# First columns' group of the base projection between the turned tiles, experts chosen in two batches, row statistics and loads spread

### What is the reference?

```python
def reference(x, up_w, gate_w, local_point, local_approx_output, fuse_weight, discount_factor,
              ffn_gate_w, ffn_up_w, ffn_down_w, W_base, b_base, W_router, A, B):
    x = x + _layernorm(_L0_attn_ref(_layernorm(x), up_w, gate_w, ...))    # x is 8192 x 4096, f32
    x = x + _layernorm(_L0_ffn_ref(_layernorm(x), W_base, b_base, W_router, A, B))

def _L0_attn_ref(h, ...):                       # S = 1024, F = 9984, 6 power terms
    ...
    return approx_out + ffn_out                 # 7 products of S rows and one of F rows, all to 4096

def _L0_ffn_ref(xf, W_base, b_base, W_router, A, B):      # 8 experts, TOP_K = 2, RANK = 16
    base = xf @ W_base.T + b_base                          # 4096 x 4096
    logits = xf @ W_router.T
    rw, sel = top_k(logits, 2)
    w = einsum('tk,tke->te', softmax(rw), one_hot(sel, 8))
    h = einsum('td,erd->ter', xf, A)
    lora = einsum('ter,te,eor->to', h, w, B) * 2.0
    return base + lora
```

### What does the change do?

- Down product: the statistics of a finished pass go, a quarter each, behind the first four positions of the next pass; the scales and the completed rows of tile 0 go behind positions 4, 5 and 6 of the last pass.
- Change of sweeps: seven half blocks of the second sweep are issued ahead of the first stores of C, five more between the two groups of stores; before it was none ahead and seven between. Each row of C has a semaphore of its own for its store.
- Second layer: the first half of C is read into four buffers where there was one; x of tiles 3 to 7 is loaded from GpSimd's queue, between pairs of loads of the first group of weights; the turned tiles use 2 banks of PSUM where they used 5.
- The first four tiles' base projections (column group 0) stand behind the turned tiles 4, 5 and 6, the experts are chosen for tiles 0 to 3 after the statistics of tile 5 and for tiles 4 to 7 at the end.

```diff
 sync:
-        for idx in range(7, H0[NP]):
+        for idx in range(7, H0[NP] + 7):
             half_block(idx)
         for qp in range(2):
             e.wait_ge(v3, v3n(2 * NP - 1, qp, 6, 1))
             for j in range(4):
                 i = 4 * qp + j
-                e.dma_start(sc_c0[i], C[:, i * 2048:(i + 1) * 2048]).then_inc(c_st[j], 16)
+                e.dma_start(sc_c0[i], C[:, i * 2048:(i + 1) * 2048]).then_inc(c_st[i], 16)
             if qp == 0:
-                for idx in range(H0[NP], H0[NP] + 7):
+                for idx in range(H0[NP] + 7, H0[NP] + 12):
                     half_block(idx)
-        for idx in range(H0[NP] + 7, H0[2 * NP]):
+        for idx in range(H0[NP] + 12, H0[2 * NP]):
...
+        for i in range(7):
+            if i < 6:
+                e.wait_ge(c_ld, 16 * (i + 2))
+                e.wait_ge(v4, 2 * i + (1 if i < 4 else 2))
+                e.dma_start(c0r[C0BUF[i + 2]][:, :], sc_c0[i + 2]).then_inc(c_ld, 16)
+            e.wait_ge(v4, 2 * i + 2)
+            e.dma_start(sc_x1[i], xr[i % 3][:, :]).then_inc(x_st[i % 3], 16)
 gpsimd:
+        for i in range(5):
+            if i == 4:
+                e.wait_ge(v4, 9)
                 e.dma_start(bfl[:, :], b_fl).then_inc(bf_ld, 16)
+            else:
+                e.wait_ge(v4, 2 * i + 2)
+                for q in (2 * i, 2 * i + 1):
+                    e.dma_start(W[0][q][:, :], w_b_p[0, q]).then_inc(w_ld[0][q], 16)
+            e.wait_ge(x_st[i % 3], 16 * (i // 3 + 1))
+            e.wait_ge(a4n, 2 * i + 2)
+            e.wait_ge(v4s, 5 * i + 1)
+            t = TILES[i + 3]
+            e.dma_start(xr[i % 3][:, :], x_in[t * 128:(t + 1) * 128, :]).then_inc(
+                xs_ld[i % 3], 16)
 tensor:
+        for i in range(8):
+            turns(i)
+            e.wait_ge(ra_ld, 16)
+            if i >= 1:
+                router(e, i - 1)
+            if i == 4:
+                base(0, 0)
+            if i == 5:
+                base(0, 1)
+            if i == 6:
+                turn_hw(0)
+                e.wait_ge(bf_ld, 16)
+                low_rank(0, 0)
+                low_rank(0, 1)
+                base(0, 2)
+                low_rank(0, 2)
+                base(0, 3)
+                low_rank(0, 3)
+        router(e, 7)
+        e.wait_ge(a4e, 32)
+        base(0, 4)
+        base(0, 5)
+        turn_hw(1)
+        low_rank(0, 4)
+        low_rank(0, 5)
+        for c, i in ORDER5[6:]:
 vector, down product:
+                    if complete is not None and pos < 4:
+                        if pos == 0:
+                            e.wait_ge(v3, v3n(*complete, 6, 1))
+                        row_stats(*complete, pos)
+                    if g == NG - 1 and qp == 1 and pos == 4:
+                        first_scales(e, 0)
+                    if g == NG - 1 and qp == 1 and pos >= 5:
+                        first_rows(e, 0, pos - 5)
...
-                if last:
-                    e.wait_ge(v3, v3n(g, qp, 6, 1))
-                    row_stats(sweep, g, qp)
-                if g == NG - 1:
-                    first_scales(e, qp)
-                    if qp == 0:
-                        first_rows(e, 0)
+                complete = (g, qp) if last else None
 vector, second layer (behind the statistics of tile i):
+            if i == 5:
+                router_choice(e, 0)
+            if i == 6:
+                turned_rows(e, 0)
+                for n in (0, 1):
+                    evict_base(e, n)
+        for n in (2, 3):
+            evict_base(e, n)
+        router_choice(e, 1)
+        turned_rows(e, 1)
```

More of the change, by code:

```diff
@@ L106, in build_core_program @@
     xr = [at("xr_%d" % i, 122880 + 16384 * i, 4096) for i in range(3)]
-    c0r = at("c0r", 87040, 2048)
+    c0r = [at("c0r%d" % i, o, 2048) for i, o in enumerate((87040, 196608, 32768, 40960))]
     xn = [at("xn_%d" % i, 95232 + 4096 * i, 2048, BF16) for i in range(2)]
@@ L116, in build_core_program @@
     Fr = [at("Fr0", 122880, 4096), at("Fr1", 139264, 4096)]
[L117 to L120, removed]
+    X1r = [at("X1r0", 155648, 4096), at("X1r1", 95232, 4096)]
+    fe = [at("fe%d" % i, (49152, 155648)[i // 4] + 2048 * (i % 4), 512) for i in range(8)]
+    bfl = at("bfl", 87040, 4096, BF16)
+    bias = at("bias", 112128, 512)
     hwT = at("hwT", 208896, 1024, BF16)
     bn5 = [at("bn5a", 211456, 192), at("bn5b", 86016, 192)]
-    rt = at("rt", 87040, 512)
-    hw = at("hw", 89088, 1024, BF16)
+    rt = [at("rt0", 204800, 256), at("rt1", 57344, 256)]
+    hw = [at("hw0", 206848, 512, BF16), at("hw1", 59392, 512, BF16)]
     identb = at("identb", 212224, 128, BF16)
@@ L149, in build_core_program @@
     b_st = [S("block_stored_%d" % i) for i in range(2)]
-    c_st = [S("c0_stored_%d" % i) for i in range(4)]
+    c_st = [S("c0_stored_%d" % i) for i in range(8)]
     c_ld = S("c0_loaded")
+    xs_ld = [S("x_loaded_by_gpsimd_%d" % i) for i in range(3)]
     x_st = [S("x1_stored_%d" % i) for i in range(3)]
@@ L155, in build_core_program @@
     bi_ld = S("bias_loaded")
+    f0_st = [S("f_first_stored_%d" % i) for i in range(4)]
     f_st = [S("f_stored_%d" % i) for i in range(4)]
@@ L279, in n5, with bank5, fe5 @@
         return 8 * c + i if c < 6 else 48 + 2 * i + c - 6
+    def bank5(n):
+        return 3 + n % 2 if n < 8 else (n - 8) % 5
+    def fe5(n):
+        return fe[n if n < 4 else 4 + n % 4]
+    RB = ((2, 0), (2, 1), (2, 2), (5, 0), (6, 0), (6, 1), (6, 2), (7, 0))
+    C0BUF = (0, 1, 0, 1, 0, 1, 2, 3)
     ORDER5 = [(c, i) for c in range(6) for i in range(8)]
@@ L339, in sync @@
                 i = 4 * qp + j
-                e.dma_start(sc_c0[i], C[:, i * 2048:(i + 1) * 2048]).then_inc(c_st[j], 16)
+                e.dma_start(sc_c0[i], C[:, i * 2048:(i + 1) * 2048]).then_inc(c_st[i], 16)
             if qp == 0:
-                for idx in range(H0[NP], H0[NP] + 7):
+                for idx in range(H0[NP] + 7, H0[NP] + 12):
                     half_block(idx)
-        for idx in range(H0[NP] + 7, H0[2 * NP]):
+        for idx in range(H0[NP] + 12, H0[2 * NP]):
             half_block(idx)
-        for i in range(8):
-            t = TILES[i]
[L349 to L367, removed]
@@ new lines, in sync @@
+        e.dma_start(bias[:, :], bb_bc[:, 0:512]).then_inc(bi_ld, 16)
+        e.wait_ge(p3, END3 - 56)
+        for j in range(8):
+            e.wait_ge(c_st[j], 16)
+        e.dma_start(c0r[0][:, :], sc_c0[0]).then_inc(c_ld, 16)
+        for i in range(3):
+            if i < 2:
+                e.wait_ge(p3, END3 - 28)
+            else:
+                e.wait_ge(p3, END3)
+                e.wait_ge(c_ld, 16)
+                e.dma_start(c0r[1][:, :], sc_c0[1]).then_inc(c_ld, 16)
+            t = TILES[i]
+            e.dma_start(xr[i][:, :], x_in[t * 128:(t + 1) * 128, :]).then_inc(x_ld[i], 16)
@@ new lines, in store_f @@
+        def store_f(n):
+            c, i = ORDER5[n]
+            e.wait_ge(v5e, n + 1)
+            e.dma_start(sc_f[i][:, c * 512:(c + 1) * 512], fe5(n)[:, :]).then_inc(
+                (f0_st if n < 4 else f_st)[n % 4], 16)
+        for i in range(7):
[5 more added lines that the diff above has]
+            e.dma_start(sc_x1[i], xr[i % 3][:, :]).then_inc(x_st[i % 3], 16)
@@ L368, in sync @@
+        store_f(0)
+        store_f(1)
         e.wait_ge(v4, 16)
         e.dma_start(sc_x1[7], xr[7 % 3][:, :]).then_inc(x_st[7 % 3], 16)
[L371 to L380, removed]
+        for n in range(2, 48):
+            store_f(n)
+            if n % 8 == 7 and n < 40:
+                e.dma_start(bias[:, :], bb_bc[:, (n // 8 + 1) * 512:(n // 8 + 2) * 512]).then_inc(
@@ L381, in sync @@
                     bi_ld, 16)
         for j in range(4):
-            e.wait_ge(f_st[j], 16 * 12)
+            e.wait_ge(f0_st[j], 16)
+            e.wait_ge(f_st[j], 16 * 11)
         e.wait_ge(v5n, 48)
@@ L392, in sync @@
             if i == 1:
-                e.wait_ge(v5r, 25)
-                e.wait_ge(p5t, 1)
+                e.wait_ge(p4r, 8)
             if i >= 2:
@@ L446, in gpsimd @@
         e.dma_start(wra[:, :], w_ra_p).then_inc(ra_ld, 16)
[L447 to L451, removed]
-                e.dma_start(bfl[:, :], b_fl).then_inc(bf_ld, 16)
-                e.wait_ge(v4, 16)
+        for i in range(5):
+            if i == 4:
+                e.wait_ge(v4, 9)
+                e.dma_start(bfl[:, :], b_fl).then_inc(bf_ld, 16)
+            else:
+                e.wait_ge(v4, 2 * i + 2)
[7 more added lines that the diff above has]
+                xs_ld[i % 3], 16)
+        e.wait_ge(v4, 16)
+        for c in range(1, 8):
             if c >= 2:
@@ L456, in gpsimd @@
             for q in range(8):
+                if c == 1 and q == 4:
+                    e.wait_ge(v5n, 4)
+                    for j in range(4):
+                        e.wait_ge(f0_st[j], 16)
+                if c == 1 and q == 6:
+                    e.wait_ge(v5r, 40)
                 e.dma_start(W[c % 2][q][:, :], w_b_p[c, q]).then_inc(w_ld[c % 2][q], 16)
```

(181 more changed lines are left out.)

### Where does the old version spend its time?

How to read it: one execution, slowest core, us unless ns; L and a number is a source line. 1 busy time by engine, 2 the same in 40 slices (tenths; PEclk the granted TensorE clock), 3 DMA queues, 4 the chain that set the end, 5 groups by cost and what they waited for, 6 DMA issues and landing times.

```text
span 4637.4 us, 56058 instructions; the slowest of 8 cores (4610.4 to 4637.4 us)
## 1 busy us (share of the span) xinstructions
PE 4282.7 (92%) x20024; PEld 1962.8 (42%) x20024; DVE 2257.7 (49%) x3164; ACT 483.0 (10%) x684; POOL 268.0 (6%) x510
## 2 busy tenths in 40 slices
PE   4878999999999999999999999979999998289975
PEld 2333444444444444444444444434444443244432
DVE  6575333333333333333566666666666667532123
ACT  5222111111111111111000000000000000410002
POOL 0000000000000000000000000000000000000000
PEclk9989999999999999999999999989999999689987
DMA  6666555555555555555667767776676674965568
GB/s 184 143 154 159 114 101 112 103 103 113 101 111 104 104 112 101 109 105 105 167 160 172 155 166 170 166 199 142 160 175 151 166 171 136 250 166 118 117 194 292
DMA packets 143401, 676.27 MB, mean 146 GB/s; under 512 B 16288, under 2 KB 16288, under 8 KB 113696
## 3 DMA queue, kind: packets, MB, share of 16 engines
q0 software_dynamic: 72864, 356.61, 43.7%
q1 hardware_dynamic: 70272, 316.09, 19.1%
HBM read 913.22 MB, written 116.00 MB: 222 GB/s over the span
## 4 chain that ended last, share of the span: by engine, by line
PE 84%; DMA 8%; DVE 5%; issue 2%; ACT 1%; SPq 0%; DVEq 0%; POOL 0%; ACTq 0%; POOLq 0%
PE P L528 42%; PE P L587 34%; PE P L621 7%; DMA c0r<-sc_c 2%; DMA sc_blk<-blk 1%; DMA Fr<-bb_bc 1%; DMA xr<-x_in 1%; DMA W<-w_b_p 1%; DVE X1r L1189 1%; DMA hs<-sc_blk 1%; DMA out<-X1r 1%; DVE st L838 0%; DVE bnall L1076 0%; DVE xr L1279 0%; DVE bn L1130 0%
## 5 line engine op out<-in xcount | busy, mean ns | idle before, releaser
L587 PE MATMUL P<-ru,hs 128*128 128x512 bf16 x4288 | 974.0, 381 | 23.9 <-DMA hs<-sc_blk 20.6
L1104 DVE TENSOR_TENSOR C<-P,C 128x512 f32<-128x512 f32 x1056 | 711.0, 688 | 530.2 <-PE P L587 529.3
L587 PE MATMUL P<-Tu,hs 128*128 128x512 bf16 x3216 | 740.0, 381 | 20.8 <-DVE C L1104 20.8
L587 PEld LDWEIGHTS P<-ru,hs 128*128 128x128 bf16 x4288 | 421.5, 98 | 538.2 <-issue 38.3
L587 PEld LDWEIGHTS P<-Tu,hs 128*128 128x128 bf16 x3216 | 315.9, 98 | 405.9 <-issue 31.2
L621 PE MATMUL P<-W,X 128*128 128x512 bf16 x1792 | 403.5, 383 | 25.9 <-DMA W<-w_b_p 25.9
L528 PE MATMUL P<-S2x,Tm 128*128 128x512 bf16 x1376 | 323.4, 390 | 47.8 <-ACT dl L714 32.1
L928 DVE TENSOR_TENSOR Ut<-P,Ut 128x512 f32<-128x512 f32 x117 | 80.6, 689 | 557.2 <-PE P L528 555.7
L528 PE MATMUL P<-S3x,Tm 128*128 128x512 bf16 x1376 | 316.4, 384 | 13.6 <-ACT Gt L714 7.5
L928 DVE TENSOR_TENSOR Gt<-P,Gt 128x512 f32<-128x512 f32 x117 | 80.6, 689 | 498.5 <-PE P L528 498.5
L528 PE MATMUL P<-S4x,raw 128*128 128x512 bf16 x1376 | 311.0, 379 | 3.6 <-ACT Ut L714 3.6
(11 more groups left out here) (137 smaller groups left out, 2599.7 us busy)
## 6 DMA issues: line engine op xcount, KB each, us to landing
ru<-w_dn_p POOLq DMA_DIRECT2D x268, 512.0 KB, 13.7
hs<-sc_blk SPq DMA_DIRECT2D x268, 448.0 KB, 9.2
raw<-w_fg_p POOLq DMA_DIRECT2D x78, 1024.0 KB, 10.0
raw<-w_fu_p POOLq DMA_DIRECT2D x78, 1024.0 KB, 9.9
sc_blk<-blk SPq DMA_DIRECT2D x67, 896.0 KB, 4.8
xr<-x_in SPq DMA_DIRECT2D x16, 2048.0 KB, 20.0
W<-w_b_p POOLq DMA_DIRECT2D x64, 512.0 KB, 17.6
sc_x<-xr SPq DMA_DIRECT2D x8, 2048.0 KB, 18.7
```

Source lines behind the costliest of these rows:

```text
L587: inst = e.matmul(Pb[banks[BANK[k]][j]][:, :], hs[hidx % 18][:, o:o + 128], w, start=(u == 0 and k in FIRST), stop=(u == np_ - 1), skip_gr ...
L1104: TT(dst, src, dst, ALU.add).then_inc(v3, 1)
```

### How long did it take before?

| | |
|---|---|
| time, median of 3 | 4637.12 us |
| profiled execution, its own time | 4639.18 us |
| its span (slowest core, core 3) | 4637.4 us |
| spans of the 8 cores | 4610.4 to 4637.4 us |
| TensorE busy | 4282.7 us (92%) |
| VectorE busy | 2257.7 us (49%) |
| down product, first and last matmul | 2258.8 and 3936.7 us |
| first matmul of the base projection | 4093.2 us |

### Did it help?

New time over old: 0.9915, so faster.

The changed kernel takes 4604.61 us, the median of 5 runs. The other three are 4596.88, 4598.57 and 4604.61 us; their median, 4598.57 us, is what stands beside the 4637.12 us of the kernel before, also a median of three. The ratio to the kernel before is 0.9915, with a 95% interval of 0.9892 to 0.9937: about 39 us faster, where 53 us were forecast. The profiled execution took 4604.61 us.

What follows compares the result with a forecast made beforehand. TensorE was taken to set the time nearly everywhere, with gains adding at three places where it waits: 19 (change of sweeps) + 14 (end of down product) + 20 (turned tiles) = 53 us, so 4584 us, range 4564 to 4604 us.

Steps and rivals of the forecast that it cites:

- the change of sweeps: Where TensorE waits 20.6 us for half blocks and 5.0 us for evictions: 19 us of 25.6 us would go.
- the cost to the tiles: Between the turned tiles: bound by bytes, so no faster; VectorE's wait for TensorE holds tile 7 back about 8 us.
- The main cause of the gain: Between the turned tiles: four base projections fill TensorE's gaps, worth 28 us, 20 us after tile 7's delay.
- The end of the down product: Last groups of the down product: spreading VectorE's work removes stalls and slow matmuls, 13.2 and 5.1 us, counted as 14 us.
- an allowance for tile 0's later rows: End of the down product: spread work fills VectorE's slack and tile 0's rows come later, so only 14 us counted.
- The way to a slower kernel: Saturated DMA queues: weights ahead of x delay five later tiles 13 us each, tile 7 by 65 us, giving 4649 us.

Runs made afterwards that it cites:

- the one with the later start: The changed kernel with statistics, scales and tile 0's rows put back behind whole passes of the last groups; ratio 0.996 to the kernel before.

### Why was the prediction right in direction and too high in size?

The forecast was 4584 us, 53 us faster, in a range of 4564 to 4604 us. Measured were 4604.61 us as the median of five runs and 4598.57 us as that of the three compared, about 39 us faster. The gains were where they were forecast; two terms of the sum were mis-sized, the change of sweeps and the cost to the tiles, and the sum was made for one core. The stretches below are means over the 8 cores of one execution.

- **The main cause of the gain** was named rightly: four of the 64 base projections (8 column groups times 8 tiles) run while the turned tiles wait for DMA. The stretch from the last router product to the end of column group 0 fell from 60.3 to 32.2 us, 28.1 us, for which 28 us were forecast from 13.98 us for two. With these four put back alone the kernel took 0.9974 of the time before, where the whole change took 0.9915: 27 us of some 39.
- **The end of the down product**: 14 us were forecast, from stalls of 3.70 and 9.51 us and the slow matmuls behind them (twice 5.28 us where 2.75 us are undisturbed), 18.3 us, less an allowance for tile 0's later rows that no row gave. 14.1 us came. The allowance was rightly placed and of about the right size: TensorE's idle time ahead of the first turned tile grew by 5.1 us, from 16.78 to 21.88 us, so some 19 us were gained ahead of it. With VectorE's statistics put back alone, here and at the change of sweeps, the kernel was 21 us slower and the tiles behind no faster.
- **The change of sweeps**, where the down product goes over to the second half of the columns, was the first mis-sized term. The step was that 19 us would go of the 25.6 us that TensorE waited there, 5.0 us for evictions and 20.6 us for half blocks, the loads that the matmuls read. 14.1 us came: 8.4 us before the boundary, where the evictions' waits fell from 5.0 to 0.3 us, and 5.7 us in the group behind it. There the slowest core waited 20.8 us for half blocks, against 20.6 us before. The step took the loads that were moved ahead for all that were late. Two half blocks were still issued behind the second 4 MB of stores; with these two alone issued ahead, the group fell from 63.9 to 55.1 us. The rest was bytes: then VectorE waited 17.8 us for the stores themselves.
- **The tiles** were the second. The step was that the stretch is bound by bytes, so that the tiles come no faster and no slower, and that only VectorE's wait for TensorE costs tile 7 8 us; it waits for the turned rows of the first batch, the low-rank inputs of tiles 0 to 3. The stretch from the first turned tile to the last router product grew by 13.2 us: 3.9 us up to tile 6, 8.3 us from there to tile 7 and 1.0 us behind it. So the 8 us for tile 7 was right, but not all of it is VectorE's wait (11.14 us): with the turned rows taken one tile earlier this wait was gone and the step from tile 6 to tile 7 was 4.4 us shorter, 6.4 us with the router product; with the four base projections put back it was 3.6 us shorter. The pace up to tile 6 was put at nothing and lost 3.9 us. The cause stays open: the 3.9 us are there in all four variants of the changed kernel that were run (112.4 to 113.7 us against 109.4), among them the one with the base projections put back (113.7 us) and the one with the later start (112.4 us), so neither of these two explains it. That tile 7's data now land by the time that tile 6 is turned would fit it, but the order of loads was not tried alone.
- **What held VectorE between the tiles** was not one wait before and after, although the DMA engines were full both times: before, it was the first half of C in its single buffer (5 waits on every core, 46.1 to 52.2 us); after, with four buffers, it was x (3 or 4 waits, 20.2 to 40.7 us), and on five cores one wait for C (8.4 to 10.5 us). The longest idle time of TensorE between the turned tiles before was 20.51 us and not the 19.79 us that the forecast read; nothing in its sum hangs on it.
- **The slowest core** was the third. The sum was made from one core's rows and taken for the time of the slowest. The mean span fell by 43.4 us, the slowest core's by only 35.8 us. The mean of the eight was 9.8 us under the slowest before and 17.4 us after; in the other two runs after it was 16.0 and 12.6 us under (slowest 4597.0 and 4594.7 us), and in eleven more executions of the kernel before 4.0 to 10.1 us. So the changed kernel's cores do lie further apart, and it is not chance of the profiled run alone. The stretch of the tiles spreads over 10.1 us between cores where it spread over 6.7 us; what spreads it was not tried.
- **In numbers**: against the forecast gain of 53 us the means show 43.4 us, 4.9 us less at the change of sweeps and 5.2 us more lost at the tiles, with 0.5 us back from the other stretches and rounding.
- **The way to a slower kernel**, each of five later tiles held 13 us by weights ahead of x, didn't come: it was 3.9 us for six tiles together.

The Trainium skill, "DMA: Bandwidth & Descriptors", section "Queues, rings and completion order", says that on each DMA engine the descriptors from SyncE's queue are taken in ring order, though they need not finish in it. The trace agrees: two loads of 448 KB issued behind four stores of 1 MB held TensorE 17.16 us at once, and with them ahead of the stores its waits for half blocks came to at most 6.4 us together. The same page's section "Issuing engines are not separate DMA queues" says that transfers started by different engines run on the same 16 DMA engines, and that starting them from several saves only the time of starting. What was measured goes with it: with x loaded from GpSimd's queue the DMA share between 4020 and 4040 us was 0.99, where it was 1.04 with x from SyncE's, and the tiles came no faster. No run moved x alone, so this is not shown by itself.

### What carries over to other kernels?

Fill a stretch that waits for DMA with TensorE work that is needed later anyway; four pieces of 7 us gave 28 us and cost the tiles 2.4 us. When loads are moved ahead of stores in one queue, count which load is the last that the next pass needs, as one that stays behind the stores keeps most of the wait (20.8 us where it was 20.6 us). When an engine in the chain of the tiles is given a side task, give it only inputs that are ready by then: the same task one tile later made VectorE stand for 11 us while the DMA engines were idle, and cost the last router product 6.4 us. And a gain summed up on one core is not yet the gain of the slowest: here the mean span fell by 43.4 us and the slowest core's by 35.8 us.

### What did the runs show of the hardware?

- A full share of the 16 DMA engines isn't one rate: in the stretch of the tiles a share of 0.99 went with 355 GB/s after and 1.04 with 278 GB/s before.
- An exponential between two square roots cost ScalarE a table load on the way back, 1.28 us, and the first choice of experts put it into the chain of tile 6: VectorE waited 1.69 us for the root where it waited 0.41 us for tile 7's.
- Twelve matmuls of the down product took 2.75 us undisturbed, and 5.28 us behind stalls of 3.70 and 9.51 us; the 196 of the group behind the change of sweeps took 47.77 us between eight short waits and 44.17 us with three waits.
- A gain ahead of loads is partly lost to waiting for them: with VectorE's statistics put back, TensorE came 7.9 us later to the change of sweeps and waited 9.4 to 15.1 us there for half blocks; with them spread it waited 16.7 to 24.5 us. That the loads had less time is the likely reason; it was not tried by itself.
